# Second pass of the down projection in the gate and up accumulators, four context buffers, and a new order of the tails

## The edit

- Pass 1 of the down projection writes gp (tile 2 of the chunk) and upp (tile 3) for chunks 1 to 7 instead of yp; the copies of those tiles read there. From chunk 2 on, the gate stage waits until all four tiles of the previous chunk are copied, and the down passes wait for fewer copies.
- In the feed-forward stage TensorE's order is unchanged but for where the loop is cut. On VectorE each copy is moved ahead by one tail: tail, copy, tail, copy instead of copy, tail. At the end of the kernel two tails follow the last copy.
- The context has four buffers of one tile instead of two, with four semaphores; tiles 0 to 3 are loaded in the attention stage. Each later load waits for the statistics of four tiles before instead of two.
- Stage D writes the normalized attention in float32 into x1's own slot instead of a separate bfloat16 buffer, and now waits for the store of x1 of two iterations before.
- The gate weights are loaded in four pieces with a semaphore each instead of two with one; the gate stage waits for the piece that it needs.
- The load of x2T for chunk 0 stands after tile 7 in the SyncE queue instead of tile 11. It waits for the xn2 stores of chunk 0.

The diff, without the declarations of semaphores, the indices of ctxb (`t % 2` becomes `t % 4` throughout) and the declarations of buffers:

```diff
@@ ffn_ycopy_t(v, gt)
+        if gt >= 4 and gt % 4 >= 2:
+            ysrc = (hold["gp"], hold["upp"])[gt % 2][:, 0:DM]
+        else:
+            ysrc = hold["yp"][:, (gt % 2) * DM:(gt % 2 + 1) * DM]
         v.tensor_copy(hold["y_sb"][:, (gt % 2) * DM:(gt % 2 + 1) * DM],
-                      hold["yp"][:, (gt % 2) * DM:(gt % 2 + 1) * DM]).then_inc(sm.s_yraw, 1)
+                      ysrc).then_inc(sm.s_yraw, 1)
@@ ffn_gateup(te, c)
+        if c >= 2:
+            te.wait_ge(sm.s_yraw, 4 * c)
...
+            te.wait_ge(s_wg_t[hc // 6], 16)
             te.wait_ge(s_wu_t[hc % 3], 16 * (8 * c + hc // 3 + 1))
@@ ffn_down(te, c, pas)
-        te.wait_ge(sm.s_yraw, 4 * c + 2 * pas)
+        if pas == 0:
+            if c == 1:
+                te.wait_ge(sm.s_yraw, 4)
+            elif c >= 2:
+                te.wait_ge(sm.s_yraw, 4 * c - 2)
+        elif c == 0:
+            te.wait_ge(sm.s_yraw, 2)
...
+                if pas == 1 and c >= 1:
+                    tgt = (hold["gp"], hold["upp"])[k]
+                    off = 0
+                else:
+                    tgt = hold["yp"]
+                    off = k * DM
                 for half in (0, 1):
                     mm = te.matmul(
-                        hold["yp"][:, k * DM + half * 512:k * DM + half * 512 + 512],
+                        tgt[:, off + half * 512:off + half * 512 + 512],
@@ attention stage, sync
-                for t in range(2):
+                for t in range(4):
@@ layernorm stage, gpsimd
-                for half in (0, 1):
...
+                for qq in range(4):
...
@@ layernorm stage, sync
                 for t in range(NT):
-                    if t >= 2:
-                        sy.wait_ge(sm.s_v3a, t // 2)
+                    if t >= 4:
+                        sy.wait_ge(sm.s_v3a, t // 2 - 1)
                         sy.dma_start_transpose(
...
                     if t >= 3:
                         sy.wait_ge(sm.s_v4a, (t - 1) // 2)
                     sy.dma_start(xb3[:, (t % 3) * DM:(t % 3 + 1) * DM],
                                  x_in[t * 128:(t + 1) * 128, :]).then_inc(s_xlv[t % 3], 16)
-                    if t == 11:
+                    if t == 7:
                         x2t_loads(sy, 0)
@@ layernorm stage, tensor
-                te.wait_ge(sm.s_wgu, 32)
                 ffn_gateup(te, 0)
@@ layernorm stage, vector, stage_E
                         ins = v.tensor_add(x1b[:, sl:sl + DM],
-                                           ln2b[:, (t % 2) * DM:(t % 2 + 1) * DM],
+                                           x1b[:, sl:sl + DM],
                                            xb3[:, (t % 3) * DM:(t % 3 + 1) * DM])
@@ layernorm stage, scalar, stage_D
-                    if it >= 1:
-                        s.wait_ge(sm.s_v4a, it)
+                    if it >= 2:
+                        s.wait_ge((sm.s_sp3b0, sm.s_sp3b1)[it % 2], 64 * (it // 2))
...
-                        s.activation(ln2b[:, (t % 2) * DM:(t % 2 + 1) * DM],
+                        s.activation(x1b[:, (t % 4) * DM:(t % 4 + 1) * DM],
@@ feed-forward stage, tensor
                 ffn_down(te, 1, 0)
+                ffn_down(te, 1, 1)
                 for c in range(2, NC4):
-                    ffn_down(te, c - 1, 1)
                     ffn_gateup(te, c)
                     ffn_down(te, c, 0)
-                ffn_down(te, NC4 - 1, 1)
+                    ffn_down(te, c, 1)
@@ feed-forward stage, scalar
-                    for g in range(4 * c - 6, 4 * c - 3):
+                    for g in range(4 * c - 6, 4 * c - 2):
                         ln4_t(g)
                     for hc in range(24):
                         ffn_silu(s, c, hc)
-                    ln4_t(4 * c - 3)
@@ feed-forward stage, vector
                 tail_t(0)
                 tail_t(1)
+                ffn_ycopy_t(v, 2)
+                ffn_ycopy_t(v, 3)
                 for c in range(2, NC4):
-                    for g in range(4 * c - 6, 4 * c - 3):
-                        ffn_ycopy_t(v, g)
-                        tail_t(g)
+                    tail_t(4 * c - 6)
+                    ffn_ycopy_t(v, 4 * c - 4)
+                    tail_t(4 * c - 5)
                     ffn_ycopy_t(v, 4 * c - 3)
+                    tail_t(4 * c - 4)
+                    ffn_ycopy_t(v, 4 * c - 2)
+                    tail_t(4 * c - 3)
+                    ffn_ycopy_t(v, 4 * c - 1)
                     for hc in range(24):
                         ffn_tt(v, c, hc)
-                    tail_t(4 * c - 3)
-                for g in range(26, 32):
-                    ffn_ycopy_t(v, g)
-                    tail_t(g)
+                tail_t(26)
+                ffn_ycopy_t(v, 28)
+                tail_t(27)
+                ffn_ycopy_t(v, 29)
+                tail_t(28)
+                ffn_ycopy_t(v, 30)
+                tail_t(29)
+                ffn_ycopy_t(v, 31)
+                tail_t(30)
+                tail_t(31)
```

More of the change, by code:

```diff
@@ L176, in build_nc @@
               "s_wgu s_wua s_wub s_wuc s_wud s_x2t0 s_x2t1 s_x1f0 s_x1f1 s_gu s_sg s_hu s_dpe s_yraw "
-              "s_bn4 s_v5a s_s5a s_v5b s_s5b s_oady s_out0 s_out1 s_dph s_wd0 s_wd1 s_wd2 s_wd3").split():
+              "s_bn4 s_v5a s_s5a s_v5b s_s5b s_oady s_out0 s_out1 s_dph s_wd0 s_wd1 s_wd2 s_wd3 s_wg0 s_wg1 s_wg2 s_wg3").split():
         sem(n)
@@ L190, in build_nc @@
     s_wd_t = (sm.s_wd0, sm.s_wd1, sm.s_wd2, sm.s_wd3)
+    s_wg_t = (sm.s_wg0, sm.s_wg1, sm.s_wg2, sm.s_wg3)
     def ffn_silu(s, c, hc):
@@ L594, in _ @@
                     sy.dma_start_transpose(
-                        ctxb[:, (t % 2) * 1040:(t % 2 + 1) * 1040],
-                        ctxT_d[:, t * 128:(t + 1) * 128]).then_inc(s_ct[t % 2], 16)
+                        ctxb[:, (t % 4) * 1040:(t % 4 + 1) * 1040],
+                        ctxT_d[:, t * 128:(t + 1) * 128]).then_inc(s_ct[t % 4], 16)
             @blk.tensor
@@ L719, in _p3a @@
             nc.sbuf_tensor("p3_attn", [128, 4 * DM], F32) as attnb,
-            nc.sbuf_tensor("p3_ln2", [128, 2 * DM], BF16) as ln2b,
             nc.sbuf_tensor("p3_x1", [128, 4 * DM], F32) as x1b,
@@ L732, in _p3a @@
         ):
-            s_ct = (sm.s_ctl0, sm.s_ctl1)
+            s_ct = (sm.s_ctl0, sm.s_ctl1, sm.s_ctl2, sm.s_ctl3)
             s_xlv = (sm.s_xl0, sm.s_xl1, sm.s_xl2)
@@ L749, in _ @@
                     g.wait_ge(pp, 16 * 4 * 8)
-                for half in (0, 1):
-                    srcw = wgT_d[:, half * (FF // 2):(half + 1) * (FF // 2)]
+                for qq in range(4):
+                    srcw = wgT_d[:, qq * (FF // 4):(qq + 1) * (FF // 4)]
                     dst = hold["wg_sb"][:].rearrange("p (dc c) -> p dc c", dc=8)[
-                        :, :, half * (FF // 2):(half + 1) * (FF // 2)]
+                        :, :, qq * (FF // 4):(qq + 1) * (FF // 4)]
                     g.dma_start(dst,
-                                srcw.rearrange("(dc p) c -> p dc c", p=128)).then_inc(sm.s_wgu, 16)
+                                srcw.rearrange("(dc p) c -> p dc c", p=128)).then_inc(s_wg_t[qq], 16)
                 wu_loads(g, 0, 0, 8)
@@ L815, in stage_A @@
                         t = 2 * it + k
-                        v.wait_ge(s_ct[t % 2], 16 * (t // 2 + 1))
+                        v.wait_ge(s_ct[t % 4], 16 * (t // 4 + 1))
                     if it >= 2:
@@ L820, in stage_A @@
                         t = 2 * it + k
-                        cb = ctxb[:, (t % 2) * 1040:(t % 2 + 1) * 1040]
+                        cb = ctxb[:, (t % 4) * 1040:(t % 4 + 1) * 1040]
                         ins = v.tensor_copy(zgb[:, pb * 32 + k * 16:pb * 32 + (k + 1) * 16],
@@ L1139, in build_nc @@
         hold["ctxb"] = es.enter_context(
-            nc.sbuf_tensor("p3_ctx", [128, 2 * 1040], BF16))
+            nc.sbuf_tensor("p3_ctx", [128, 4 * 1040], BF16))
         _p2()
```

## What the kernel has to compute

```python
x = x + layernorm(attention(layernorm(x), Wq, bq, Wk, bk, Wv, bv))   # block-sparse, BigBird pattern
x = x + layernorm(ffn(layernorm(x), w_gate, w_up, w_down))

# ffn, hidden size 3072, integer weights times 1/127:
gate = x @ wg.T;  up = x @ wu.T
y = (silu(gate) * up) @ wd.T
```

## The kernel as it stood

| | |
|---|---|
| median of 3 runs | 2671.11 us (2598.43 to 2843.29) |
| the profiled execution | 2595.2 us, span 2593.6 us |
| busy: TensorE matmul, VectorE, ScalarE, GpSimd | 65%, 33%, 23%, 13% of the span |
| granted TensorE clock, mean of each core | 0.822 to 0.826 |
| the chain that ended last, by engine | PE 37%, DVE 13%, DMA 5%, ACT 4% |
| TensorE idle from 1050 us on, before gate matmuls for x2T | 264.1 us, 2 times |
| the same, before down matmuls for the copy to y_sb | 234.1 us, 15 times |
| the same, before gate matmuls for the product hswb | 128.9 us, 6 times |

### One profiled run, no edit

How to read it: one execution, slowest core, us unless ns; L and a number is a source line. 1 busy time by engine, 2 the same in 40 slices (tenths; PEclk the granted TensorE clock), 3 DMA queues, 4 the chain that set the end, 5 groups by cost and what they waited for, 6 DMA issues and landing times.

```text
span 2593.6 us, 31843 instructions; the slowest of 8 cores (2589.0 to 2593.6 us)
## 1 busy us (share of the span) xinstructions
PE 1688.5 (65%) x11234; PEld 808.4 (31%) x11234; DVE 865.4 (33%) x2468; ACT 602.3 (23%) x807; POOL 339.0 (13%) x510
## 2 busy tenths in 40 slices
PE   0079999877777600043641663878969788796975
PEld 0034444345445400021220221333424333342432
DVE  3423434344344325444444333121231312223132
ACT  2411111354664401113211222120111111011110
POOL 1012121112112100010100110110201101021110
PEclk9999999867667755577776886998979899898988
DMA  9823232222111183369674755363855736475451
GB/s 230 248 76 89 62 88 56 96 83 66 52 67 45 33 142 87 116 117 158 113 140 106 102 76 148 41 83 69 77 98 52 115 37 69 86 74 101 50 87 60
DMA packets 359499, 239.36 MB, mean 92 GB/s; under 512 B 313008, under 2 KB 314672, under 8 KB 357296
## 3 DMA queue, kind: packets, MB, share of 16 engines
q0 software_dynamic: 225456, 111.33, 30.9%
q1 hardware_dynamic: 120064, 92.43, 14.3%
q10 hardware_dynamic: 13824, 33.56, 3.6%
HBM read 205.53 MB, written 75.63 MB: 108 GB/s over the span
## 4 chain that ended last, share of the span: by engine, by line
PE 37%; DVE 13%; DMA 5%; ACT 4%; issue 4%; SPq 2%; ACTq 1%; DVEq 0%; POOL 0%; POOLq 0%
PE gp L237 12%; PE yp L257 12%; PE upp L242 12%; DMA p_ctx<-ctxT_d 4%; DVE p_attn L836 2%; DVE p_attn L834 1%; DVE p_x L874 1%; ACT p_ln L932 1%; DVE y_sb L218 1%; ACT ostage L1045 1%; SPq L296 1%; DVE bst3b L881 1%; DVE bst L841 1%; ACT p_xn L953 1%; DVE bst L843 1%
## 5 line engine op out<-in xcount | busy, mean ns | idle before, releaser
L237 PE MATMUL gp<-x2T,wg_sb 128*128 128x512 bf16 x1536 | 375.8, 389 | 394.4 <-DMA x2T<-xn_d 264.1
L257 PE MATMUL yp<-wd_sb,hswb 128*128 128x512 bf16 x1536 | 366.7, 404 | 235.6 <-DVE y_sb L218 234.1
L207 DVE TENSOR_TENSOR hswb<-hswb,upp 128x256 bf16<-128x256 bf16 x384 | 143.8, 417 | 705.0 <-PE upp L242 481.3
L242 PE MATMUL upp<-x2T,wu_sl 128*128 128x512 bf16 x1536 | 365.7, 381 | 0.0
L237 PEld LDWEIGHTS gp<-x2T,wg_sb 128*128 128x128 bf16 x1536 | 151.8, 99 | 585.5 <-issue 413.5
L271 POOL DMA_DIRECT2D wu_sl<-wuT x192 | 168.2, 877 | 1193.6 <-PE upp L242 1175.1
L257 PEld LDWEIGHTS yp<-wd_sb,hswb 128*128 128x128 bf16 x1536 | 156.7, 103 | 445.6 <-issue 287.1
L667 ACT ACTIVATE arenaB<-pp 128x768 bf16<-128x768 f32 (+2 forms) x312 | 232.2, 1084 | 145.9 <-PE pp L624 145.9
L197 ACT ACTIVATE hswb<-gp 128x512 bf16<-128x512 f32 x192 | 114.0, 597 | 497.2 <-PE gp L237 497.0
L242 PEld LDWEIGHTS upp<-x2T,wu_sl 128*128 128x128 bf16 x1536 | 151.4, 99 | 185.5 <-issue 7.8
L624 PE MATMUL pp<-qt_buf,kt_buf 64*64 64x64 bf16 (+2 forms) x3232 | 156.6, 311 | 76.0 <-ACT arenaB L667 63.5
(11 more groups left out here) (79 smaller groups left out, 1031.7 us busy)
## 6 DMA issues: line engine op xcount, KB each, us to landing
wu_sl<-wuT POOLq DMA_DIRECT2D x192, 256.0 KB, 5.2
xbuf<-x_in SPq DMA_DIRECT2D x32, 512.0 KB, 11.4
p_x<-x_in SPq DMA_DIRECT2D x32, 512.0 KB, 5.2
x_d<-p_x ACTq DMA_DIRECT2D x32, 512.0 KB, 6.6
x1f<-x_d SPq DMA_DIRECT2D x32, 512.0 KB, 5.0
out<-obuf POOLq DMA_DIRECT2D x32, 512.0 KB, 5.9
ctxT_d<-cstage POOLq DMA_DIRECT2D x128, 65.0 KB, 2.0
xn_d<-xn1buf ACTq DMA_DIRECT2D x32, 256.0 KB, 8.1
```

The source lines that it names most:

```text
L207: v.tensor_tensor(hold["hswb"][:, hc * 512 + o:hc * 512 + o + 256], hold["hswb"][:, hc * 512 + o:hc * 512 + o + 256], hold["upp"][:, (ghc ...
L237: mm = te.matmul(gsl, hold["wg_sb"][:, dc * FF + hc * 128:dc * FF + (hc + 1) * 128], xsl(dc), start=(dc == 0), stop=(dc == 7))
L242: mm = te.matmul(usl, hold["wu_sl"][:, (hc % 3) * 1024 + dc * 128: (hc % 3) * 1024 + (dc + 1) * 128], xsl(dc), start=(dc == 0), stop=(dc = ...
L257: mm = te.matmul(hold["yp"][:, k * DM + half * 512:k * DM + half * 512 + 512], hold["hswb"][:, hc * 512 + tt * 128: hc * 512 + tt * 128 + ...
```

## Timing with the edit

Change in run time: -5.0%.

The kernel got faster by more than was forecast: 2476.4 us in the median against 2602.53 us before (over ten executions; the 2671.11 us given above was the median of three), at a ratio of 0.9504 (interval 0.948 to 0.9527). The ratio is not the quotient of the two medians, as it leaves out the executions in which one die ran at a lower granted clock and took longer. The forecast was 2500 us, 2480 to 2540. The profiled execution after took 2465.5 us; its cores end between 2440.6 and 2464.0 us, those of before between 2589.0 and 2593.6 us.

The account below looks back on a forecast made before the run. TensorE was taken to bound the kernel from the feed-forward stage on; 73 us (chunks 2 to 6), 23 (chunk 7), 7 and -7 (tails) sum to 96 us, attention end about zero: from 2595 to 2500 us, range 2480 to 2540.

Parts of the forecast that it names:

- Main cause: Down projection: with pass 1 in gp and upp, TensorE's waits for copies of yp mostly go, 96 us in sum.
- Failed step 1: Feed-forward chunks 2 to 6: each loses 15.8 - 1.2 = 14.6 us of waits, 73 us together.
- Failed step 2: Attention end and layernorm stage: 10 us gained by early context tiles, 11 us lost by moved x2T loads, about zero.
- tiles 2 and 3 that come early: Context loads: of the four buffers' tiles only these come early, gaining about 10 us.
- x2T at tile 7: SyncE queue: waits about 12 us for stores, then issues for 11.85 us; 18 us against about 7 at tile 11, 11 lost.
- four buffers bring little: Layernorm stage: context transposes stand behind an x load waiting for the previous second layernorm; only about 10 us gained.
- the small terms: Feed-forward ends: pass 0 of chunk 1 starts one tail earlier (7 us), one more tail follows the last matmul (-7 us).
- The strongest way to miss: Blocked queue delays several layernorm iterations and the copies' chain outlasts the passes: 50 us or more back, 2550 us or above.

Follow-up runs that it names:

- layernorm part alone: Kernel before plus four context buffers, float32 stage D output, gate weights in four pieces and x2T at tile 7, feed-forward part unchanged: ratio 0.9917.
- feed-forward part alone: Kernel before plus pass 1 in gp and upp, the gate stage's wait for copies and the new copy order, layernorm stage unchanged: ratio 0.9585.

## Afterwards

### Why the prediction was right in its direction and its waits, and too small

**Main cause: confirmed.** Most of the gain comes from the feed-forward stage: with that part of the change alone the kernel took 0.9585 of the time before (0.9481 to 0.9689), some 108 of the 129 us. The traces make it 115 us. With pass 1 of the down projection in gp and upp, which stand empty at that time, a chunk of 512 tokens takes 136.4 instead of 153.4 us. TensorE no longer waits for the copies of yp: 15.76 us before pass 0 became 1.22 us, 8.43 us before pass 1 became nothing, and one wait of 8.45 us came in before the gate stage. These three waits were forecast to 0.1 us, 96 us in all against 95.6 in the traces. What made the forecast of 95 us too small by a quarter are two steps: matmuls priced at the same time behind a wait as without one (18.8 us), and the end of the attention and the layernorm stage put at zero (14 us on the profiled cores).

**Failed step 1: only the waits were summed.** "So chunks 2 to 6 lose 15.8 - 1.2 = 14.6 us each" left out what follows a wait; they lose 17.0 us. Behind each wait of 8 or 16 us the clock is granted at 0.50 for the first 3.6 us, so that the first eight matmuls take 3.57 us instead of 1.89, and it is below 1.00 in the next 3.6 us too (0.97 behind 8.43 us, 0.76 behind 15.76 us). The two passes took 23.3 to 23.6 and 22.7 to 22.9 us before, at a mean granted clock of 0.89 to 0.92, and take 20.8 us each now at 1.00. The gate stage, which had no wait before, has one now and is 2.1 us longer (85.1 against 83.0 us). Two slow starts per chunk became one; from chunk 1 on this is the 18.8 us. That the wait does it and not the other tensor is shown: with only the wait for the copies put back in front of pass 1, and its results still in gp and upp, pass 1 took 23.1 us at a clock of 0.90 again. The numbers stood in the profile before: the passes had 22.5 to 23.6 us there, and the eight matmuls after a wait 3.57 us where others had 1.89, as in this timeline of TensorE before:

```profile
1531.31 3.57 PE L237 MATMUL gp<-x2T,wg_sb 128*128 128x512 bf16 x8 [21.45 <-DVE hswb L207]
...
1536.59 1.89 PE L237 MATMUL gp<-x2T,wg_sb 128*128 128x512 bf16 x8
```

The Trainium skill, page "TensorE: Matmul & The Clock Gate", section "What's actually happening", says that a clock gate passes a share of the pulses by how busy TensorE has been, with 1.2 GHz for an idle or cold engine. The 0.50 behind waits of 8 us and the 1.00 behind 1.22 us agree with it.

**Failed step 2: "Attention end: about zero", with 10 us gained and 11 lost.** The layernorm part alone ran at 0.9917 of the time before (0.9879 to 0.9955), 21 us. Both terms were mis-sized. The tiles 2 and 3 that come early were priced by the ordinary wait for a context transpose, about 10 us; but the wait that they remove was the longest of the stage, 39.65 us. It fell together with the weight loads (DMA share 1.04 from 910 to 960 us), and 22.51 us of it went by in the SyncE queue, which took that long to issue the transpose of tile 3 where 1.2 to 2.1 us are usual later. That the weight loads are the reason was not tried by leaving them away. Some of that wait passed on to the next pair of tiles (8.34 us became 27.65), and 39.65 + 8.34 - 27.65 = 20 us were left. With the two tiles loaded only at the start of the stage, but with no wait for their buffers, 13 of the 20 us were left (mean of eight cores). And x2T at tile 7 cost about 4 us up to iteration 6, not 11 (133.4 us from iteration 2 to 6, and 129.6 with the load put back at tile 11): the queue waited 7.5 us for the stores where 12 were forecast and issued in 10.2 us instead of 11.85.

**Not explained: about 8 us more.** From iteration 6 to the copy of tile 2 it took 466.8 us against 474.7 before (means of eight cores). The issue order is the same there, but the transposes land sooner: the waits before iterations 12 and 13 fell from 10.4 and 12.6 to 7.7 and 9.6 us. Some 3 of the 8 us come and go without any cause in this stage: with the feed-forward part alone, which leaves the stage as it was, the stretch took 471.3 us. It took 470.4 with the layernorm part alone. The cores also end 23 us apart now, against under 5 before, and up to the copy of tile 2 the slowest core shows less of the gain (14.2 us in the profiled execution) than the mean of the cores (25 us).

**Right: four buffers bring little because of the queue's order.** Each pair of transposes stood behind an x load that waits for the end of the second layernorm of the iteration before, so two more buffers could not make them much earlier: with four buffers and x2T still at tile 11 it took 129.6 us from iteration 2 to 6, with two 131.5. With four buffers and the transposes issued in front of those x loads, and nothing else changed, VectorE's waits for the context fell from 130.7 to 24.4 us, and the kernel took 0.9144 of the time before (0.9116 to 0.9172), 94 us less than with the change as it stands.

**Right: the small terms.** The feed-forward stage begins one tail earlier (6.0 us, 7 forecast), and one tail more follows the last matmul (5.1 us, 7 forecast). The strongest way to miss, a blocked queue and a chain of copies that gives 50 us back, did not occur. In a pass 1 of 20.8 us two copies of yp and two tails took 13.3 us of VectorE's time (17 were forecast), and VectorE then stood idle for 7.46 us; pass 0 waited only for the last product.

### What to carry to other kernels

A wait of TensorE that is taken away can be worth more than its length: price it with the matmuls behind it, which the rows show at their slow and at their fast rate (here 1.9 to 2.8 us for each wait of 8 to 16 us), and charge the same for each new wait. More buffers helped here only once the load that fills them could be issued earlier: look at what stands in front of it in its queue and what that waits for. And price a wait that goes by its own row, not by the ordinary one of its kind.

### What was not expected of the hardware

- Eight matmuls of 512 columns behind 8.4 us of idle time took 3.57 us at a granted clock of 0.50, and the next eight ran at 0.99 (2.00 us). The length of the wait does not say what follows: behind waits of 15.76 us the passes took 23.3 to 23.6 us, behind those of 8.43 us 22.5 to 22.9, but behind waits of 34.40 and 45.59 us only 22.36 and 22.69 us. In the 3.6 us after the first 3.6 the clock was 0.76 behind one wait of 15.76 us and already 1.00 behind the one of 45.59 us.
- VectorE waits 6 to 15 us for a pair of context transposes before most of the iterations that wait for one, but 24 to 42 us while the gate and up weights are loaded.
- Once the waits for transposes are mostly gone, a wait that the change moved shows up. With the transposes in front of the x loads, the chain that ended last has stage D of iteration 2 behind the stores of iteration 0 (start, us, what):

```profile
973.16 11.48 DMA xn_d<-p_xn
984.73 2.38 ACT p_x L951 x2
```
